# Picks for TensorE's gathers by a comparison of two float16 tensors

## What was changed

`pick_id`, which held one float32 node number a partition for each of 25 blocks, becomes a float16 tensor with each number repeated 32 times. The pick, before a comparison of a tensor with a scalar a partition, becomes a comparison of two tensors: the 512 sources as 16 runs of 32, and the 32 equal node numbers read again for each run.

```diff
+ID_RUN = 32
...
-        pick_id = sb("pick_id", [P, NJ], F32)
+        pick_id = sb("pick_id", [P, NJ, ID_RUN], F16)
...
-            nc.gpsimd.iota(pick_id[:], [[P, NJ]], base=-2048, channel_multiplier=1,
+            nc.gpsimd.iota(pick_id[:], [[P, NJ], [0, ID_RUN]], base=-2048, channel_multiplier=1,
...
-                nc.vector.tensor_scalar(picks[:, g % 2, j], src_h[:, g % 2], pick_id[:, j:j + 1], None,
-                                        ALU.is_equal).then_inc(s_pick, 1)
+                n = PICK_GROUP * P // ID_RUN
+                nc.vector.tensor_tensor(picks[:, g % 2, j].rearrange("p (a b) -> p a b", b=ID_RUN),
+                                        src_h[:, g % 2].rearrange("p (a b) -> p a b", b=ID_RUN),
+                                        pick_id[:, j:j + 1].broadcast_to([P, n, ID_RUN]), ALU.is_equal).then_inc(s_pick, 1)
```

## What the kernel has to compute

```python
h = relu(layernorm(x))
hW  = einsum('nd,tdf->tnf', h, W_edge) + b_edge[:, None, :]
msg = hW[etypes, src]                          # one row per edge
seg = dst * 16 + etypes
msg = msg / segment_count(seg)[seg][:, None]
agg = segment_sum(msg, dst, num_segments=3125)
hN  = einsum('nd,tdf->tnf', h, W_node) + b_node[:, None, :]
out = x + relu(hN[ntypes, arange(3125)] + agg)
```

## Baseline

| what | value |
| --- | --- |
| median of 3 runs | 945.21 us (944.45 to 952.21) |
| profiled execution: its time, its span | 947.11 us, 945.4 us |
| TensorE matmul busy | 811.6 us, 86% |
| GpSimd busy | 684.8 us, 72% |
| VectorE busy | 576.3 us, 61% |
| ScalarE busy | 150.6 us, 16% |
| chain that ended last | PE 41%, POOL 27%, DMA 14%, issue 11%, DVE 5% |
| GpSimd's gathers: idle before them | 199.8 us of issue, 16.8 us for TensorE's `acc` |
| TensorE's first tile | from 62.34 us |

### Profiler output for the unedited kernel

How to read it: one execution, slowest core, us unless ns; L and a number is a source line. 1 busy time by engine, 2 the same in 40 slices (tenths; PEclk the granted TensorE clock), 3 DMA queues, 4 the chain that set the end, 5 groups by cost and what they waited for, 6 DMA issues and landing times.

```text
span 945.4 us, 20863 instructions
## 1 busy us (share of the span) xinstructions
PE 811.6 (86%) x7089; PEld 615.4 (65%) x7089; DVE 576.3 (61%) x2439; ACT 150.6 (16%) x341; POOL 684.8 (72%) x714
## 2 busy tenths in 40 slices
PE   0489999889979999989989889899898999898766
PEld 0256767667757777767767667667666767676446
DVE  5875657557647567657557567467465576455245
ACT  2511111111111111111111111111111111111000
POOL 1477777777777777777777777777777777777771
PEclk9999999999999999999999999999999999998687
DMA  7533333332333333433333333333333332333230
GB/s 218 168 82 86 88 90 83 89 94 79 91 92 84 91 92 82 91 91 83 89 90 80 91 90 79 92 88 81 91 80 91 91 90 78 83 82 83 80 82 25
DMA packets 60633, 85.27 MB, mean 90 GB/s; under 512 B 13265, under 2 KB 48850, under 8 KB 60402
## 3 DMA queue, kind: packets, MB, share of 16 engines
q0 software_dynamic: 33120, 67.87, 27.2%
q1 hardware_dynamic: 15266, 9.99, 3.6%
q10 hardware_dynamic: 12144, 6.03, 2.9%
HBM read 79.85 MB, written 4.00 MB: 89 GB/s over the span
## 4 chain that ended last, share of the span: by engine, by line
PE 41%; POOL 27%; DMA 14%; issue 11%; DVE 5%; ACT 0%; POOLq 0%; DVEq 0%; SPq 0%; ACTq 0%
POOL rows L451 27%; PE p_gather L1039 19%; DMA rows<-h_table,src_T 12%; PE acc L1030 9%; PE p_even L1096 3%; PE p_odd L1096 3%; PE p_count L1020 3%; PE p_even L1052 2%; PE acc L1000 2%; DVE picks L759 1%; DMA x_sb<-in_x 1%; DVE part L834 1%; DVE onehot L751 1%; DVE picks L670 0%; DVE stats L719 0%
## 5 line engine op out<-in xcount | busy, mean ns | idle before, releaser
L451 POOL DMA_INDIRECT rows<-h_table,src_T x690 | 672.6, 975 | 216.5 <-issue 199.8
L1039 PE MATMUL p_gather<-h,picks 128*128 128x384 bf16 x2300 | 484.3, 329 | 0.5
L1030 PE MATMUL acc<-onehot,rows 128*128 128x128 bf16 x2070 | 244.8, 234 | 56.0 <-DMA rows<-h_table,src_T 55.4
L1039 PEld LDWEIGHTS p_gather<-h,picks 128*128 128x128 bf16 x2300 | 205.7, 101 | 70.2 <-DVE picks L759 2.3
L759 DVE TENSOR_SCALAR picks<-src_h,pick_id 128x512 bf16<-128x512 f16 x575 | 207.1, 365 | 10.9 <-PE p_gather L1039 10.9
L1030 PEld LDWEIGHTS acc<-onehot,rows 128*128 128x128 bf16 x2070 | 147.5, 101 | 95.4 <-issue 74.2
L751 DVE TENSOR_SCALAR onehot<-iota_w,rel_T 128x128 bf16<-128x128 bf16 x782 | 202.9, 270 | 1.1 <-DVE rel_T L742 0.7
L1020 PE MATMUL p_count<-onehot,one_col 128*128 128x128 bf16 x782 | 173.9, 222 | 26.2 <-ACT counts_T L590 19.5
L769 DVE TENSOR_TENSOR sums<-sums,acc 128x128 f32<-128x128 f32 x130 | 37.1, 286 | 166.2 <-ACT sums L574 122.4
L1020 PEld LDWEIGHTS p_count<-onehot,one_col 128*128 128x128 bf16 x782 | 79.0, 101 | 57.4 <-issue 33.6
L574 ACT ACTIVATE sums<-acc 128x384 f32<-128x384 f32 (+1 forms) x131 | 63.1, 482 | 327.6 <-PE acc L1030 320.9
(11 more groups left out here) (124 smaller groups left out, 322.5 us busy)
## 6 DMA issues: line engine op xcount, KB each, us to landing
rows<-h_table,src_T POOLq DMA_INDIRECT x690
src_b<-in_src ACTq DMA_DIRECT2D x23, 256.0 KB, 5.3
nty_row<-in_node_type SPq DMA_DIRECT2D x1, 1562.5 KB
out<-outb SPq DMA_DIRECT2D x24, 64.0 KB
h_table<-h SPq DMA_DIRECT2D x2, 672.0 KB
x_sb<-in_x SPq DMA_DIRECT2D x2, 448.0 KB, 10.9
h_table<-h SPq DMA_DIRECT2D x1, 576.0 KB
w_n<-in_L_gnn_W_node SPq DMA_DIRECT2D x1, 512.0 KB
```

Source lines behind the costliest of these rows:

```text
L451: return nc.gpsimd.indirect_dma_start(rows[:, slot].rearrange("p k d -> p (k d)"), None, table, bass.IndirectOffsetOnAxis(ap=idx, axis=0))
L1030: last = nc.tensor.matmul(w, lhsT=of[:, k], rhs=hot, start=False, stop=False, skip_group_check=True)
L1039: last = nc.tensor.matmul(p_rows, lhsT=picks[:, g % 2, j, q * P:(q + 1) * P], rhs=h3[:, j].rearrange("p k d -> p (k d)"), start=j == 0, st ...
```

## Expected

The prediction took GpSimd's gathers to pace most of the kernel, with VectorE's added work nearly all in slack. It summed 945 + 5 (cost) - 6 (fewer collisions) = 944 us, range 930 to 964.

## Timing with the edit

Change in run time: +3.3%.

The changed kernel takes 979.49 us (median of 4 runs, 978.33 to 981.22) against 948.01 us for the kernel before (with a fourth run; 944.45 to 952.21): a ratio of 1.033, 95% interval 1.028 to 1.039. It is slower, by about 31 us. The profiled execution took 978.7 us with a span of 977.0 us.

What follows compares the result with a forecast made beforehand.

Steps and rivals of the forecast that it cites:

- GpSimd's gathers set the pace: Most of the kernel: 690 gathers from 43.3 to 924.8 us, one every 1.28 us, waiting only 16.8 us for TensorE.
- the sum: Whole kernel: 945 us, plus 5 us of cost, minus 6 us from fewer collisions, giving 944 us.
- The price of the new pick: VectorE's picks: 480 ns each, 133 more, between 347 and 685; 76 us of VectorE work, nearly all in slack.
- The failed step: Gathers: 20 us looks like collisions with VectorE, picks own perhaps half, and TensorE passes on about 6 us of gain.
- The start: 50 picks in a row at the kernel's beginning: 6.7 us more, all but about 2 hidden by GpSimd's 24-slot ring.
- The path to slower that was named: Crowded tiles of each block: picks at 685 ns, VectorE passes TensorE's pace, about 970 us; slower by over 1%: 0.26.

## Looking back

### Why the prediction was wrong

The main cause: GpSimd's 690 gathers pace the kernel, and a gather that meets a run of VectorE's picks and one-hots without a gap can be held, at worst until the run is over. The new pick lengthens these runs. Gathers take 706.1 us instead of 672.6, which is 33.5 us of a span that grew by 31.6. A memset of 0.11 us between the picks, with the new form kept, brings the gathers back to 674.0 us and the kernel to 948.17 us, level with 949.09 before on the same chip.

- GpSimd's gathers set the pace: right, and it held more strictly than the sum allowed for. The span less the gathers' busy time is 272.8 us before (945.4 - 672.6), 270.9 after, and 269.6 to 271.0 in all six variants, whose gathers took 674.0 to 712.8 us. What the gathers lose, the kernel loses, but for some 3 us.
- The price of the new pick: a term of the sum that was sized too high. It was put at 480 ns, 133 more than the old pick's median, and VectorE's added work at 76 us. Measured were 418 ns and 28.1 us (604.4 - 576.3). The Trainium skill, "VectorE: DVE Perf Modes", its perf-mode tier table, has a bfloat16 two-tensor operation at half the rate of one with a scalar. The trace's difference of 71 ns (418 - 347) for 512 float16 elements is below the 133 ns that halving the rate gave as an estimate.
- The failed step: that collisions between VectorE and the gathers belong to the one-tensor picks, because these stretch (to 569 ns) and two-tensor masks do not, so that the change would give back 6 us. That an instruction does not stretch was no sign that it meets no gather: the new picks stay within 404 to 456 ns while one gather takes 8.67 us among them. The old picks' stretching was VectorE's part of the price, and VectorE has time to spare: 25 of them took 7.93 us where they let six gathers pass at 0.95 us, and 6.64 us where they held one for 7.11. Stretching does not save the gathers either: picks from float32 sources reached 722 ns, and a gather was still held for 8.05 us. The term had the wrong sign: 24.2 us lost after the start instead of 6 gained.
- That two tensor inputs are needed for a hold was the first explanation, and it fell as well: with the old pick kept at one tensor input but made longer by float32 sources (478 ns) the kernel took 984.5 us, and with one more one-input comparison for each later pick 980.48 us.
- The start: forecast at 2 us, since the ring of 24 slots was to hide TensorE's late start. It was GpSimd that was held: the first 24 gathers took 9.3 us more, 7.7 of it in one gather. With the new form at the start alone the kernel took 956.72 us against 952.05, 4.7 us more; with the new form everywhere but at the start 972.32. The 50 picks that were read as one row stand as 25 in a row and then 25 in pairs with a one-hot between.
- The path to slower that was named, crowded tiles on VectorE at a pick of 685 ns, was not the one: the run with a memset has more VectorE work than the change (609.8 us against 604.4) and none of its loss.

The Trainium skill, "SBUF — State Buffer", section "Who interferes with whom", calls the port pair that VectorE and GpSimd share an exclusive lock that the first one takes for a whole instruction, and lists a vector instruction with two SBUF inputs among those that contend with GpSimd's reads. The trace agrees that GpSimd is shut out, but the hold here outlasts an instruction: 8.67 us, across 25 picks of 0.335 us each.

What stays open: who gets in when a run and a gather meet, and what lets a held gather go. In the profiled executions, the first 25 old picks of the start held a gather once (7.11 us, in the run with one more one-input comparison for each later pick) and let the gathers pass at about 0.95 us three times (the kernel before among them); 25 new picks in a row held one both times. That is too few to give odds. The kernel before may thus lose such a gather in some of its executions, which its one profile cannot show. Nor does every hold last as long as the run: the second 25 picks of the start, in pairs with a one-hot between and without a gap, held six gathers in the changed kernel for 0.42 us each (1.36 us against a median of 0.946), where a catch-up with a one-hot after every pick held one for 1.39 us (2.34 us). That it is a lock on an SBUF port was not measured either.

### What to carry to other kernels

When a stream of GpSimd's indirect gathers paces a kernel, look at the maximum and the mean of its gathers beside the median, and at what VectorE does without a gap while a long one is open; slack in VectorE's busy time says nothing about it. Where two engines collide, instructions that do not stretch are no sign that nothing collides: it can be the other engine that waits. Where VectorE has slack, a short instruction that lets the gathers in between long 16-bit ones can be worth more than a faster instruction.

### What was not expected of the hardware

A gather was held not for one VectorE instruction but across many: 8.67 us over 25 two-tensor picks, 7.11 us over 25 one-tensor ones, 2.34 us over a catch-up of five tiles' one-hots and three picks. A memset of 64 float32 numbers (0.11 us) between the picks was enough to prevent it, and at the start 25 picks with memsets between them followed each other every 0.35 us, against 0.335 without. The comparison of float16 with a run of 32 numbers read again took 418 ns for 512 elements, 71 ns more than with a scalar, while float32 sources with a scalar took 478.
